# Last scan row: two of four turned tiles are scaled by ScalarE and summed over the steps by TensorE

### Which function is being tuned?

```python
def step(state, xs):
    d_t, B_t, C_t, u_t = xs
    dA = jnp.exp(d_t[..., None] * A)
    state = state * dA + (d_t * u_t)[..., None] * B_t[:, None, :]
    y_t = jnp.einsum('ben,bn->be', state, C_t)
    return (state, y_t)
...
y = y + D[None, :, None] * u
y = y * jax.nn.silu(z)
return jnp.swapaxes(y, 1, 2)
...
x = x + jnp.tanh(g_xattn[0]) * _L0_xattn_ref(ctx_1024, _layernorm(x, axis=-1), ...)
```

### Which lines change?

In the last row only, tiles 2 and 3 of each step are no longer added by VectorE. ScalarE reads the turned tile, scales it by the column of C and writes it into SBUF (in `sp_l`, which is free by then); TensorE multiplies the scaled tile by the identity and accumulates over the 16 steps in the two `work` banks, one per tile. At the end VectorE adds each bank once to `acc`. Tiles 0 and 1, and rows 0 to 2, stay as they were. The change also makes the next block use two semaphores for the loads of x in place of four.

```diff
+    ADDED = 2
...
+        scaled = sp_l[:].rearrange("p (s h) l -> p s h l", h=LT - ADDED)
...
         def added(b, n, i):
-            return LT * (NS * b + n) + i + 1
+            if b < B - 1:
+                return LT * (NS * b + n) + i + 1
+            return LT * NS * b + (ADDED * n + i + 1 if i < ADDED else ADDED * (NS - 1) + i + 1)
+
+        def by_sum(b, i):
+
+            return b == B - 1 and i >= ADDED
+
+        def counted(n, i):
+
+            return (LT - ADDED) * n + i - ADDED + 1
...
+            elif by_sum(b, i):
+                eng.wait_ge(scaled_done, counted(n, i))
...
+            def scaled_of(b, n):
+                if n == 0:
+                    act.wait_ge(delta_done, ET * B)
+                for i in range(ADDED, LT):
+                    g = place["state", b, n, i]
+                    act.wait_ge(turned_done, g + 1)
+                    if n >= 2:
+                        act.wait_ge(summed, counted(n - 2, i))
+                    nc.scalar.activation(scaled[:, n % 2, i - ADDED, :], turned[g % 2][:], ACT.Copy,
+                                         scale=c_col[:, b % 2, i, 48 + n:49 + n]).then_inc(scaled_done, 1)
...
                     decay_of(b, n, 0)
+                    if b == B - 1 and n >= 2:
+                        scaled_of(b, n - 2)
...
+            scaled_of(B - 1, NS - 2)
+            scaled_of(B - 1, NS - 1)
...
+            def sum_of(b, tiles):
+                for i in tiles:
+                    dve.wait_ge(summed, counted(NS - 1, i))
+                    dve.wait_ge(init_done, LT * b + i + 1)
+                    nc.vector.tensor_tensor(acc[:, b % 2, i, :], work[i - ADDED][:], acc[:, b % 2, i, :], ALU.add).then_inc(add_done, 1)
...
-                        if last:
+                        if last and not by_sum(last[0], 2 * j):
                             add_of(*last, (2 * j, 2 * j + 1))
...
-            add_of(*last, range(LT))
-            last_mul(B - 1)
-            x1_of(B - 1)
+            add_of(*last, range(ADDED))
+            last_mul(B - 1, range(ADDED))
+            x1_of(B - 1, range(ADDED))
+            sum_of(B - 1, range(ADDED, LT))
+            last_mul(B - 1, range(ADDED, LT))
+            x1_of(B - 1, range(ADDED, LT))
...
+            def sum_of(n):
+                if n == 0:
+                    pe.wait_ge(relu_done, ET * B)
+                for i in range(ADDED, LT):
+                    pe.wait_ge(scaled_done, counted(n, i))
+                    nc.tensor.matmul(work[i - ADDED][:], ident[:], scaled[:, n % 2, i - ADDED, :], start=(n == 0), stop=(n == NS - 1))\
+                        .then_inc(summed, 1)
...
                     turn_state(b, n, 1)
+                    if b == B - 1 and n:
+                        sum_of(n - 1)
...
+            sum_of(NS - 1)
```

More of the change, by code:

```diff
@@ L137, in scan_block @@
         add_done = sem("add_done")
+        scaled_done = sem("scaled_done")
+        summed = sem("summed")
         z_done = sem("z_done")
@@ L546, in add_of, with x1_of @@
                                                    acc[:, b % 2, i, :], ALU.mult, ALU.add).then_inc(add_done, 1)
-            def x1_of(b):
-                for i in range(LT):
+            def sum_of(b, tiles):
[3 more added lines that the diff above has]
+                    nc.vector.tensor_tensor(acc[:, b % 2, i, :], work[i - ADDED][:], acc[:, b % 2, i, :], ALU.add).then_inc(add_done, 1)
+            def x1_of(b, tiles=range(LT)):
+                for i in tiles:
                     dve.wait_ge(mul_done, LT * b + i + 1)
@@ L552, in x1_of, with last_mul @@
                                                    ALU.mult, ALU.add).then_inc(x1_done, 1)
-            def last_mul(b):
+            def last_mul(b, tiles):
                 dve.wait_ge(sz_done, 2 * (b + 1))
-                for i in range(LT):
+                for i in tiles:
                     dve.wait_ge(add_done, added(b, NS - 1, i))
@@ L834, in moe_block @@
         consts = sem("consts")
-        x_in = [sem(f"x_in{b}") for b in range(B)]
+        x_in = [sem("x_in_first"), sem("x_in_rest")]
         raw_in = [sem("raw_in_even"), sem("raw_in_odd")]
@@ L940, in _ @@
             for b in range(1, B):
-                sp.dma_start(xs[:, b], x1[b].rearrange("(t p) d -> p t d", p=P)).then_inc(x_in[b], 16)
+                sp.dma_start(xs[:, b], x1[b].rearrange("(t p) d -> p t d", p=P)).then_inc(x_in[1], 16)
             sp.wait_ge(filled_in, 4)
@@ L1152, in stats_of @@
             def stats_of(b):
-                dve.wait_ge(x_in[b], 16)
+                dve.wait_ge(x_in[min(b, 1)], 16 * (B - 1) if b else 16)
                 for i in range(LT):
```

### Where does the old version spend its time?

One profiled execution on the slowest core, in us unless ns is written; L12 is line 12 of the kernel. 1 busy time (PEld: TensorE's weight loads), 2 busy tenths in 40 slices (PEclk: granted clock), 3 DMA queues, 4 the chain that ended last, 5 costly groups with the idle time before them and its releaser, 6 DMA issues. The chain is left out here.

```text
span 1526.3 us, 18442 instructions
## 1 busy us (share of the span) xinstructions
PE 1248.9 (82%) x6338; PEld 695.4 (46%) x6339; DVE 986.2 (65%) x1348; ACT 565.4 (37%) x913; POOL 606.0 (40%) x403
## 2 busy tenths in 40 slices
PE   7876877877555627986998567999999999999998
PEld 3444444544444523433776333454445444544443
DVE  7898999999999968653656365755353335333222
ACT  5557746756744523442444143431131003100000
POOL 0766976985996605585787202000200020000000
PEclk8885985797555558997999878999999999999999
DMA  6001103102000047476666525121400040000000
GB/s 242 1 23 47 56 15 111 56 1 111 21 35 28 1 131 250 130 151 169 185 189 192 180 83 169 60 65 42 124 1 0 1 124 0 1 1 28 1 0 28
DMA packets 47991, 116.51 MB, mean 76 GB/s; under 512 B 7998, under 2 KB 9228, under 8 KB 46640
## 3 DMA queue, kind: packets, MB, share of 16 engines
q1 hardware_dynamic: 38912, 88.55, 17.6%
q0 software_dynamic: 9008, 27.02, 6.4%
HBM read 84.16 MB, written 31.40 MB: 76 GB/s over the span
## 5 line engine op out<-in xcount | busy, mean ns | idle before, releaser
L278 POOL TENSOR_TENSOR s_drive<-s_du,s_b_all 128x1024 f32<-128x1024 f32 x128 | 303.2, 2383 | 143.1 <-DVE s_state L533 105.3
L533 DVE TENSOR_TENSOR_SCAN s_state<-scan_decay,s_drive 128x1024 f32<-128x1024 f32 x128 | 291.7, 2279 | 2.8 <-POOL s_drive L278 2.8
L657 PE MATMUL scan_turned<-s_ident,s_state 128*128 128x128 f32 x1024 | 206.8, 362 | 101.5 <-DVE s_acc L545 99.8
L657 PEld LDWEIGHTS scan_turned<-s_ident,s_state 128*128 128x128 f32 x1024 | 163.7, 188 | 172.2 <-DVE s_state L533 130.2
L407 ACT ACTIVATE scan_decay<-s_delta,s_a_neg 128x511 f32<-128x511 f32 x256 | 165.9, 682 | 174.5 <-DVE s_state L533 174.3
L1872 DVE SCALAR_TENSOR_TENSOR f_hid<-ffn_u,f_sg 128x512 f32<-128x512 f32 x64 | 44.2, 691 | 227.8 <-PE ffn_u L1997 227.8
L1997 PE MATMUL ffn_g<-f_xt,f_wg 128*128 128x512 f16 x768 | 180.3, 385 | 13.2 <-DVE f_hid L1872 11.8
L545 DVE SCALAR_TENSOR_TENSOR s_acc<-scan_turned,s_c_col,s_acc 128x512 f32<-128x512 f32 x256 | 178.6, 736 | 17.6 <-PE scan_turned L657 15.5
L2006 PE MATMUL ffn_out<-f_wo,f_h 128*128 128x512 f16 x768 | 175.6, 379 | 1.4 <-DVE f_wo L1802 1.4
L1997 PE MATMUL ffn_u<-f_xt,f_wl 128*128 128x512 f16 x768 | 176.7, 380 | 0.0
L1686 POOL TENSOR_TENSOR f_rstd<-f_var_eps,f_half 128x4 f32<-128x4 f32 x8 | 8.2, 1025 | 395.9 <-DVE f_var_eps L1825 395.9
(11 more groups left out here) (219 smaller groups left out, 1628.6 us busy)
## 6 DMA issues: line engine op xcount, KB each, us to landing
expert_out_scratch<-m_xs SPq DMA_DIRECT2D x39, 256.0 KB, 2.0
s_b_all<-b_rows_scratch SPq DMA_DIRECT2D x4, 2048.0 KB, 7.2
s_b_all<-b_rows_scratch SPq DMA_DIRECT2D x4, 1536.0 KB, 8.0
m_raw_up<-w_up SPq DMA_DIRECT2D x10, 512.0 KB, 6.6
m_raw_dn<-w_down SPq DMA_DIRECT2D x10, 512.0 KB, 7.6
s_xs<-x SPq DMA_DIRECT2D x4, 1024.0 KB, 5.7
x_scratch<-s_xs SPq DMA_DIRECT2D x4, 1024.0 KB, 4.3
m_xs<-x_scratch SPq DMA_DIRECT2D x4, 1024.0 KB, 11.5
```

What stands on the lines that cost most here:

```text
L278: nc.gpsimd.tensor_tensor(drive[:, k % RING], du[:, b % 2, 2 * j:2 * j + 2, :], b_all[:, n, :].unsqueeze(1).broadcast_to([P, 2, L]), ALU.m ...
L533: nc.vector.tensor_tensor_scan(dst, by, add, 0.0, ALU.mult, ALU.add).then_inc(scan_done, 1)
L657: mm = nc.tensor.transpose(dst[:, e * P:(e + 1) * P], src(e), ident[:])
```

### How long did it take before?

| | |
|---|---|
| time, median of 3 runs | 1529.78 us (1529.7 to 1535.23) |
| profiled execution: time, span | 1528.09 us, 1526.3 us |
| PE (TensorE matmul) busy | 1248.9 us (82%) |
| DVE (VectorE) busy | 986.2 us (65%) |
| ACT (ScalarE) busy | 565.4 us (37%) |
| POOL (GpSimd) busy | 606.0 us (40%) |
| first and last start of a scan (line 533) | 43.3 and 540.3 us |

### What did the forecast say?

The prediction took VectorE to bound the last row: 15 pairs of adds at 1.30 us save 19.5 us, less 2.5 us for TensorE hold-ups, giving 17 us and a forecast of 1513 us, range 1507 to 1521 us.

### Faster or slower?

Faster: a run takes 1.0% less time than it did.

The changed kernel took 1515.87 us (median of 6 runs, 1515.17 to 1523.49) against 1532.32 us before (6 runs, 1529.39 to 1535.23): a ratio of 0.9895, 95% interval 0.9869 to 0.9921. The spans of the two profiled executions are 1513.7 and 1526.3 us, 12.6 us apart; the profiled run of before (1528.09 us) was quicker than all six timed ones, so the traces show less than the medians.

What follows compares the result with a forecast made beforehand.

Steps and rivals of the forecast that it cites:

- VectorE bounds the last row, and a pair of adds is worth 1.30 us: Last row: VectorE is busy for all 20 us of a 20 us stretch; each pair of adds takes 1.30 us.
- A plain step takes 5.68 us: Last row: a step of two units goes from 6.98 us to 2 x 2.19 + 1.30 = 5.68 us.
- 15 pairs of adds saved inside the row, 19.5 us, and an even tail: Last row: 15 x 1.30 = 19.5 us saved; after the last scan, as many VectorE operations with two more handovers, counted even.
- 2.5 us off for TensorE, whose sums hold up the turns at half clock: Last row: sums ahead of turns of tiles 2 and 3 delay the next scan by up to 1 us; 2.5 us deducted.
- The forecast of GpSimd's load, 4.72 of 5.68 us: Last row: GpSimd needs 2 x 2.36 = 4.72 us a step and must keep up with 5.68 us.
- Two sums cost 1.8 us at half clock, so TensorE needs 5.7 us a step: Last row, TensorE at half clock: four turned tiles 3.9 us plus sums 1.8 us make 5.7 us a step.
- The clock rises for part of the row: Last row: the fuller TensorE should be granted a clock higher than 0.50 for part of the row.
- What is saved arrives at the end: Behind the scan block: the next block starts after this one, so the saving, 17 us, reaches the end.

### Why the total was right and several of its steps were not

The forecast was 1513 us with a range of 1507 to 1521 us, 17 us under the time before; 1515.87 us was measured, 16.4 us under the median of before by its side. Below, "the row" is the scan block's last row, from its first scan to its last, and "the tail" is what follows up to the last VectorE operation of the block.

- **VectorE bounds the last row, and a pair of adds is worth 1.30 us.** Right, and the main cause of the outcome. With the adds alone taken away the row fell from 115.05 to 100.15 us; with the clock alone raised, from 0.50 to 0.78, by matmuls that nobody reads, it stayed at 115.04 us. A plain step takes 5.68 us, as forecast.
- **15 pairs of adds saved inside the row, 19.5 us, and an even tail.** The sum was right, its place was not: 14 pairs (18.2 us) lay ahead of the last scan, and the fifteenth stood in the tail, which so lost two VectorE operations and fell from 12.67 to 11.60 us.
- **2.5 us off for TensorE, whose sums hold up the turns at half clock.** Here a step failed: the amount was too small and the cause another one. The row lost 4.8 us of its 18.2. Only about 1.4 us of that is the substitute's: with the scaling and the sums both left out the row was 1.4 us shorter (100.15 against 101.56 us). The larger part, 2.6 us, is VectorE meeting GpSimd. The norm's negation of the mean, 128x4 elements, took 1.79 us instead of 0.17, and the residual update of four tiles 4.73 us instead of 3.69; moving the two small operations of the norm to GpSimd brought the row from 101.56 to 99.98 us. Before the change GpSimd's multiply had ended 0.3 us before the negation began, and its drive was half done when the residual update began; with VectorE quicker, a full multiply stood beside each. The run with the small operations moved bears this out for the negation; for the residual update it rests on these times alone. Another 0.8 us is a decay behind two table loads of ScalarE (1.28 us each) around a Silu, which a pair of adds used to hide: with the scaling and the sums left out, VectorE idled as long for it (0.73 us). The forecast of GpSimd's load, 4.72 of 5.68 us, asked whether it keeps up, not whom it meets.
- **Two sums cost 1.8 us at half clock, so TensorE needs 5.7 us a step.** Mis-sized by two: the price came from the convolution's matmuls of the same shape, and I divided their time by their records, but each such fp32 matmul has two. The two sums of a step took 1.88 us at full clock and 3.62 us in the first step, at half clock. By an estimate from these and the turns before (1.94 us for two tiles), turns and sums would have needed 3.9 + 3.6 = 7.5 us a step at half clock throughout, more than VectorE's 5.68.
- **The clock rises for part of the row.** Right, and the forecast hung on it more than it said: TensorE's granted clock was 0.50 before and 0.84 on average over the row after, and 1.00 in its last 40 us, so that the four transposes of a turned tile took 0.63 us instead of 1.09. At that clock four turned tiles and two sums are about 4.2 us (2.3 + 1.88), which fits in a step; so the doubled price of the sums hardly reached the time (the sums, with the clock that they brought, cost the row 0.7 us). That the higher clock made up for a price that was half of what it should have been was luck.
- **What is saved arrives at the end.** This step failed: of 14.6 us saved in the scan block's last row and tail, the trace shows 3.0 us given back behind it. The change also merged three loads of the next block under one semaphore, so that the second batch row's statistics wait for all three (1.09 us in the trace). The diff showed this and I gave it no price. With four semaphores again that stretch took 973.0 us instead of 976.4 us.

That the total fits owes something to chance: by the two profiled executions the gain is 12.6 us, of which the change's own stretches explain 11.6 (13.5 in the row and 1.1 in the tail, less 3.0 behind them); by the medians it is 16.4 us, and unchanged code scatters by several us (runs of the kernel before, beside the experiments, lay between 1518.83 and 1536.74 us).

On the meeting of VectorE and GpSimd, the Trainium skill, in its page SBUF — State Buffer, section "Who interferes with whom", says that a VectorE instruction with two inputs in SBUF contends with a GpSimd instruction that reads SBUF, that one in a two-port mode does so too, that one with at most one input in SBUF outside these modes does not, and that the one that comes second waits for the first to finish. The trace agrees for the residual update, which has two inputs in SBUF: the second of its four operations began while GpSimd's multiply ran, took 2.84 us, against a median of 0.74, and ended 0.6 us after that multiply. It agrees for the scans and the adds as well, which have one input in SBUF and one in PSUM: the scans kept their 2.28 us beside a busy GpSimd. The negation of the mean, whose mode no run here shows, goes further than the rule: it lasted through two GpSimd instructions, the one that ran when it began and the next, and here the measurement decides.

### What carries over to other kernels?

Take an operation off the engine that is busy without a gap, and count it at the distance between starts (1.30 us a pair), not at its duration (1.38). Then ask, for each rare operation in the loop, which neighbour it will now meet: here the plain steps gave exactly what was forecast, and most of the loss sat in a handful of rare operations that had been hidden or had met a less busy neighbour. And price every line of a diff: the one that looked like bookkeeping gave back about 3 of 14.6 us.

### What did the runs show of the hardware?

- A VectorE operation of 128x4 elements lasted through a GpSimd instruction and the next one behind it, 1.79 us in place of 0.17: it began at 445.31, while a drive multiply ran (to 445.85), and ended at 447.10, when the following multiply (445.79 to 447.07) had ended.
- A busier TensorE had its clock raised (0.50 to 0.78 over the row) without any change in the row's length (115.05 and 115.04 us): here another engine, VectorE, was the bound, busy for 115.01 us of it.
- The granted clock over the row with no sums was 0.62 with the adds alone removed and 0.55 with the scaling kept, both above the 0.50 of before, with the same 270 matmul records in each, in rows of 100.15 and 100.88 us in place of 115.05.
